# Attention with scores computed a second time by key, and one more step between the two products of the routed slots

## Chip, cores and metric

One NeuronCore of a Trainium2 chip. The time is the device time of one execution in microseconds (us); three runs of the kernel before stand below, beside one profiled execution.

## What is computed

A decoder of two layers over 16 blocks of 128 tokens with 256 features: four attentions of 16 heads with 16 features each, each followed by a residual sum and a layer norm, and three expert stages.

```python
# attention, per block: causal (1), scaled by a gate of q (2), rotary (3), on a context (4)
scores = jnp.einsum('bhqd,bhkd->bhqk', q, k) / math.sqrt(DK)
attn = jax.nn.softmax(scores, axis=-1)
out = jnp.einsum('bhqk,bhkd->bhqd', attn, v)
y = _layernorm(x + (out @ w_proj + b_proj))
# routed experts of layer 0: each token goes to one of 8, through two products
o = gelu(ln(x @ w1[e] + b1[e]) * ln_g[e] + ln_b[e]) @ w2[e] + b2[e]
```

All inputs are float32. Products that need it are made from a high and a low part (fp32r), which TensorE multiplies at the fast rate.

## The kernel before

The stages run one after the other, each in a block of its own in which every engine has its queue of instructions, written by hand with semaphores: `attention(CAUSAL)`, `experts0`, `attention(SCALED)`, `routing`, `slots`, `attention(ROTARY)`, `attention(CROSS)`, `experts1`. Results go through HBM between them.

In `attention` a step works at four blocks: p (x transposed, q, k and v made), a one step behind (parts transposed, scores, row maxima, numerators), c two behind (probabilities transposed, weighted values) and l three behind (output product, residual, norm). Twelve of the steps run in hardware loops. In a step q and k are split before transposing: `kparts`, `qhigh` and `qlow` are each transposed four times (L433, L436, L443), ScalarE and VectorE copy the keys into the diagonal blocks of `kdiag` (L414), and `scores` (L522, L523) gives 128 queries by four heads of 128 keys. VectorE takes the negated row maxima (`row_max`, L707), ScalarE the exponentials head by head with the maximum as bias (L549), TensorE transposes each of the 16 probability blocks (L529) and VectorE copies them to SBUF (L703). `weighted_values` (L538) multiplies them with v, which has a column of ones, so that the denominators come out as well (`rden`, L690). SyncE loads x and stores xo, and issues the loads for later stages (`prefetch`, L396) after the first four x loads.

GpSimd forms x plus bias (`xb`, L744), `qlow` (L747) and the reciprocal root (`rstd`, L752). At the start of the scaled stage it also fills the routed rows in HBM (L766), loads the experts' bias (L769), splits it and stores its parts; the steps begin behind that.

In `slots` 23 slots of 128 routed rows pass through four roles: x (row tile transposed), a = n-1 (first product, statistics, `hn`), c = n-2 (`hn` transposed, gelu, second product, `res`) and d = n-3 (norms, `z`, indirect store to HBM). There are four row buffers; three steps stand before the loop, and three behind it.

Of the kernel before, what the change touches and what calls it, by code (L numbers as in the profile page):

```python
# [43 lines left out]
E = 8  # L44
# [6 lines left out]
SLOTS = (TOK + E * (P - 1)) // P  # L51
UNITS = E + D // F1
# [6 lines left out]
class At:  # L59


    def __init__(self, stage, b, half, quarter):
        self.b, self.n, self.half, self.p, self.q = b, b + NB * stage, half, quarter % 2, quarter


def at(stage, b):
    return At(stage, b, b // 2, b % 4) if 0 <= b < NB else None


# [5 lines left out]


def attention_steps(eng, stage, step):


    for b in range(3):  # L80
        step(*(at(stage, b - back) for back in range(4)))
    with eng.Fori(0, (NB - 4) // 4) as j:
        for u in range(3, 7):
            step(*(At(stage, j * 4 + (u - back), j * 2 + (u - back) // 2, (u - back) % 4) for back in range(4)))
    for b in range(NB - 1, NB + 3):
        step(*(at(stage, b - back) for back in range(4)))


def program(nc, t, out):
    ctx = ExitStack()  # L90
    with ctx:
# [15 lines left out]
        routed = dram("routed_dram", [SLOTS * P, ROW])  # L107
        bias_parts = dram("bias_parts_dram", [E, 2, HID + D])
# [7 lines left out]
        QKB, VB, OTB, TB = bank[0], bank[1], bank[2], bank[3]  # L116
        SB = [bank[4], bank[5]]
        PTB = [bank[6], bank[7]]
# [4 lines left out]
        maskq = sb("maskq", [P, HG, P], BF16)  # L123
# [4 lines left out]
        v = [sb(f"v_{i}", [P, H, HP]) for i in range(2)]  # L128
# [31 lines left out]
        qkv_made = sem("qkv_made")  # L160
        qkT_made = sem("qkT_made")
        s_made = sem("s_made")
        probsT_made = sem("probsT_made")
        av_made = sem("av_made")
        o_made = sem("o_made")
        attT_made = sem("attT_made")
        proj_made = sem("proj_made")
        xT_kept = sem("xT_kept")
        probs_kept = sem("probs_kept")
        high_kept = sem("high_kept")  # L170
        qT_kept = sem("qT_kept")
        kT_kept = [sem(f"kT_kept_{i}") for i in range(2)]
        oT_kept = sem("oT_kept")
        attT_kept = sem("attT_kept")
        qk_kept = sem("qk_kept")
        klow_kept = sem("klow_kept")
        qlow_kept = sem("qlow_kept")
        v_kept = sem("v_kept")
        max_kept = sem("max_kept")
        probsT_kept = sem("probsT_kept")  # L180
        rden_done = sem("rden_done")
        att_kept = sem("att_kept")
        res_done = sem("res_done")
        ln_step = sem("ln_step")
        ln_done = sem("ln_done")
        xb_done = sem("xb_done")
        rstd_done = sem("rstd_done")
        kdiag_cleared = sem("kdiag_cleared")
        passed = sem("passed")

# [47 lines left out]
        row_loaded = sem("row_loaded")  # L238
        row_meta = sem("row_meta")
        row_sent = sem("row_sent")  # L240

        t_loaded = [sem(f"t_loaded_{i}") for i in range(4)]
        t_sent = [sem(f"t_sent_{i}") for i in range(4)]
# [43 lines left out]
        maskf = start.enter_context(nc.sbuf_tensor("maskf", [P, P], F32))  # L287
        consts = [(ident[:], t["ident"]), (maskf[:], t["maskq"]), (wqkv[:, CAUSAL], t["wqkv"][:, CAUSAL]), (wo[:, CAUSAL], t["wo"][:, CAUSAL])]
# [11 lines left out]
        with nc.Block() as block:  # L300
# [8 lines left out]
            @block.vector  # L309
            def _(dve):  # L310

                dve.wait_ge(loaded, LOADED)
                dve.tensor_copy(identb[:], ident[:])
                dve.tensor_copy(maskq[:], maskf[:].unsqueeze(1).broadcast_to([P, HG, P]))

            @block.gpsimd
            def _(pool):
# [3 lines left out]
                for i in range(2):  # L321
                    pool.memset(v[i][:], 0.0).then_inc(init, 1)
                pool.wait_ge(init, 5)
                for i in range(2):
                    pool.memset(v[i][:, :, DK:DK + 1], 1.0).then_inc(init, 1)
                pool.wait_ge(init, 7)
# [7 lines left out]

        def attention(stage, prefetch):
# [5 lines left out]

            x = [sb(f"x_{i}", [P, D]) for i in range(2)]
            cx = [sb(f"cx_{i}", [P, P]) for i in range(2)]
            xb = [sb(f"xb_{i}", [P, D]) for i in range(4)]
            xT = sb("xT", [P, KT + 1, P])

            qk = sb("qk", [P, 2, H, DK])
            kparts, qhigh, qlow = (sb(n, [P, H, 2, DK], F32R) for n in ("kparts", "qhigh", "qlow"))  # L350
            qhT, qlT = (sb(n, [P, NG, P], F32R) for n in ("qhT", "qlT"))
            kdiag = sb("kdiag", [P, NG, HG, P], F32R)
            negmax = sb("negmax", [P, NG, HG])
            probs = [sb(f"probs_{g}", [P, HG, P]) for g in range(NG)]
            probsT = [sb(f"probsT_{i}", [P, HG, P]) for i in range(2)]
# [4 lines left out]
            y = sb("y", [P, D])  # L360
# [7 lines left out]
            lin = sb("lin", [P, H])  # L368
            tanh_q = sb("tanh_q", [P, H])
            fac = sb("fac", [P, H])  # L370
            gz = sb("gz", [P, D])
            gth = sb("gth", [P, D])
            gated = sb("gated", [P, D])
            fill = sb("fill", [P, ROW])
# [3 lines left out]
            def attention_sp(sp, stage):  # L378
                src, dst = X_IN[stage], X_OUT[stage]

                def load(a):
# [4 lines left out]
                    if stage == CROSS:  # L386
                        sp.dma_start(cx[a.p][:], t["ctx"][bass.ds(a.b, 1)].rearrange("a p n -> (a p) n")).then_inc(x_loaded[a.p], 16)
# [1418 lines left out]
```

## Time and profile before

| | us |
|---|---|
| three runs, median (lowest to highest) | 1725.94 (1720.92 to 1726.95) |
| profiled execution, its own time | 1720.96 |
| its span | 1719.1 |
| TensorE, VectorE, ScalarE, GpSimd busy | 1495.5, 1192.0, 786.6, 420.0 |

The span lies 1.9 us inside the execution's own time. PE is TensorE's matmuls, PEld its weight loads, DVE VectorE, ACT ScalarE, POOL GpSimd, SPq the queue of SyncE. "Idle before" is the time an engine stood still ahead of an instruction, with what released it. A busy TensorE is not one at its peak, since matmul ends are modelled.

### The profile page before, as it was taken

The page shows a single profiled execution, that of the slowest core. Times are in us where ns is not written, and L with a number is a line of the kernel's source. Part 1 is how long each engine was busy: PE and PEld are TensorE (multiplying, and loading weights), DVE is VectorE, ACT ScalarE, POOL GpSimd, SP SyncE. Part 2 cuts the span into 40 slices and gives each one's busy share as a digit, 9 for nine tenths or more (in the row PEclk, how much of TensorE's full clock was granted, in tenths as well). Part 3 has the DMA queues.
Part 4 walks back from the last instruction along what each step waited for, and adds up shares of the span by engine and source line. Part 5 has one row for each costly group of instructions (what it writes and reads, how often), then busy time and mean ns, then how long its engine had stood idle before and what let it go on. Part 6 is the DMA issues. An engine that isn't in the chain of part 4 may idle for free. (4 is left out here: it accounts for less than half of the span.)

```text
span 1719.1 us, 32058 instructions
## 1 busy us (share of the span) xinstructions
PE 1495.5 (87%) x9738; PEld 1121.9 (65%) x9761; DVE 1192.0 (69%) x2551; ACT 786.6 (46%) x2075; POOL 420.0 (24%) x522
## 2 busy tenths in 40 slices
PE   6999979999999849999745888599997999779997
PEld 4666669998899726666542444366664677468886
DVE  4888854555454728888622777599995999757777
ACT  4676621222222127777412433477764777523332
POOL 2121131111020022232214777222111222160000
PEclk9999989999999969999857999799997999879999
DMA  5200030001000163000033221000003001010000
GB/s 171 87 23 20 16 105 25 25 12 37 12 25 0 37 256 124 19 18 18 13 134 101 57 61 44 16 20 18 24 16 122 24 31 31 18 35 1 26 13 25
DMA packets 52524, 79.97 MB, mean 47 GB/s; under 512 B 9044, under 2 KB 41813, under 8 KB 51676
## 3 DMA queue, kind: packets, MB, share of 16 engines
q1 hardware_dynamic: 48476, 66.51, 11.8%
q0 software_dynamic: 3968, 12.48, 1.9%
q8 instruction: 40, 0.66, 0.2%
q14 instruction: 40, 0.33, 0.1%
HBM read 53.93 MB, written 25.95 MB: 46 GB/s over the span
## 5 line engine op out<-in xcount | busy, mean ns | idle before, releaser
L549 ACT ACTIVATE probs<-bank,negmax 128x128 f32<-128x128 f32 x1024 | 288.3, 385 | 81.1 <-DVE negmax L707 74.9
L747 POOL TENSOR_TENSOR qlow<-qk,qhigh 128x512 fp32r<-128x512 f32 x64 | 85.1, 1330 | 531.9 <-ACT qhigh L593 531.9
L943 ACT ACTIVATE hid_high<-bank 128x512 fp32r<-128x512 f32 x128 | 76.5, 598 | 273.9 <-PE bank L897 273.9
L707 DVE TENSOR_REDUCE negmax<-bank 128x4 f32<-128x512 f32 x256 | 171.9, 685 | 33.5 <-PE bank L523 32.2
L973 DVE SCALAR_TENSOR_TENSOR hid_low<-bank,hid_high 128x512 fp32r<-128x512 f32 x128 | 87.5, 689 | 141.1 <-ACT hid_high L943 138.8
L703 DVE COPY probsT<-bank 128x512 f32<-128x512 f32 x256 | 169.4, 684 | 14.5 <-PE bank L423 12.7
L423 PE MATMUL bank<-ident,probs 128*128 128x128 f32 x1024 | 150.3, 280 | 0.0
L911 PE MATMUL bank<-wb_high,hid_high 128*128 128x256 f32 x512 | 144.3, 282 | 0.0
L913 PE MATMUL bank<-wb_high,hid_low 128*128 128x256 f32 x512 | 144.2, 282 | 0.0
L912 PE MATMUL bank<-wb_low,hid_high 128*128 128x256 f32 x512 | 144.1, 281 | 0.0
L522 PE MATMUL bank<-kdiag,qhT 128*128 128x512 f32 x256 | 131.5, 514 | 3.0 <-ACT probs L549 2.4
L423 PEld LDWEIGHTS bank<-ident,probs 128*128 128x128 f32 x1024 | 111.5, 141 | 25.4 <-issue 21.0
L538 PE MATMUL bank<-probsT,v 128*32 128x128 f32 x2048 | 99.4, 283 | 3.2 <-DVE probsT L703 1.2
L538 PEld LDWEIGHTS bank<-probsT,v 128*32 128x32 f32 x2048 | 43.1, 108 | 90.0 <-issue 63.6
L523 PE MATMUL bank<-kdiag,qlT 128*128 128x512 f32 x256 | 101.5, 397 | 0.0
L895 PE MATMUL bank<-xT_high,wa_high 128*128 128x512 f32 x256 | 101.2, 395 | 0.0
L896 PE MATMUL bank<-xT_low,wa_high 128*128 128x512 f32 x256 | 101.0, 395 | 0.0
L897 PE MATMUL bank<-xT_high,wa_low 128*128 128x512 f32 x256 | 101.0, 395 | 0.0
L477 PE MATMUL bank<-wqkv,xT 128*128 128x512 f32 x192 | 96.5, 627 | 2.8 <-ACT xT L573 2.8
L912 PEld LDWEIGHTS bank<-wb_low,hid_high 128*128 128x128 f32 x512 | 96.5, 188 | 1.3
L911 PEld LDWEIGHTS bank<-wb_high,hid_high 128*128 128x128 f32 x512 | 96.4, 188 | 1.3
L913 PEld LDWEIGHTS bank<-wb_high,hid_low 128*128 128x128 f32 x512 | 96.4, 188 | 0.0
(266 smaller groups left out, 3433.3 us busy)
## 6 DMA issues: line engine op xcount, KB each, us to landing
x_dram<-xo SPq DMA_DIRECT2D x48, 128.0 KB, 1.7
x<-x_dram SPq DMA_DIRECT2D x48, 128.0 KB, 2.0
routed_dram<-fill POOLq DMA_DIRECT2D x1, 5934.0 KB, 19.0
t_row<-routed_dram SPq DMA_DIRECT2D x23, 258.0 KB
w_raw<-in_wa SPq DMA_DIRECT2D x8, 512.0 KB, 3.5
w_raw<-in_wb SPq DMA_DIRECT2D x8, 512.0 KB, 3.5
wa<-in_wa SPq DMA_DIRECT2D x1, 4096.0 KB, 12.2
wb<-in_wb SPq DMA_DIRECT2D x1, 4096.0 KB, 23.3
```

Source lines behind the costliest of these rows:

```text
L423: ins = pe.transpose(dst[:, k * P:(k + 1) * P], src_of(k), ident[:])
L522: pe.matmul(s[:], qhT[:, g, :], kdiag[:, g], start=stage != CAUSAL, stop=False)
L523: pe.matmul(s[:], qlT[:, g, :], kdiag[:, g], start=False, stop=True).then_inc(s_made, 1)
L538: ins = pe.matmul(OTB[HP * r:HP * (r + 1), g * P:(g + 1) * P], v[c.p][:, HG * g + r, :], probsT[g % 2][:, r, :], start=True, stop=True, sk ...
L549: ins = act.activation(probs[g][:, r, :], SB[g % 2][:, r * P:(r + 1) * P], ACT.Exp, bias=negmax[:, g, r:r + 1])
L703: dve.tensor_copy(probsT[g % 2][:].rearrange("p r q -> p (r q)"), PTB[g % 2][:]).then_inc(probsT_kept, 1)
L707: dve.tensor_reduce(negmax[:, g, :], SB[g % 2][:].rearrange("p (r k) -> p r k", r=HG), AX.X, ALU.max, negate=True).then_inc(max_kept, 1)
L895: pe.matmul(z[:], wah[u][:, k, w], xTh[:, k, cols(g)], start=k == 0, stop=False)
L896: pe.matmul(z[:], wah[u][:, k, w], xTl[:, k, cols(g)], start=False, stop=False)
L911: pe.matmul(o, hidh[i % 2][:, c, w], wbh[u][:, c, :], start=c == 0, stop=False)
L912: pe.matmul(o, hidh[i % 2][:, c, w], wbl[u][:, c, :], start=False, stop=False)
L913: ins = pe.matmul(o, hidl[i % 2][:, c, w], wbh[u][:, c, :], start=False, stop=c == HC - 1)
```

## The change

Attention is rebuilt. A step now works at six blocks: p, h (one behind), a (two), c (three), l (four) and m (five), 21 steps a stage, all written out. The q and k of a block are put in one tile `raw`, transposed four times as they are, split into a high part (ScalarE) and a low part (VectorE) and stored to HBM by five DMAs (`put_parts`). SyncE loads them back in two forms, four DMAs each (`forms`): `plain` and `diag`, in which 48 partitions hold three combinations of high and low for 16 features of a head, one head in partitions 0 to 47 and one in 64 to 111. So one product of 128 rows by 256 columns gives the scores of two heads. They are made twice: by query (`scores`) for the row maxima only, and by key (`scores_by_key`), where the maxima enter the product as two more rows of `qdi`, against rows of ones (`unit`) in `kpl`. For this the 16 maxima of each query are transposed, split and put in place by four small DMAs (`put_max`). The exponential of a product by key is directly what `weighted_values` needs: ScalarE makes four instructions of 512 columns, and the transposes of probabilities and their copies go. In the causal stage each of the two products has its mask product in bf16. The rotary sum into `raw` moves from VectorE to GpSimd.

Besides: the fill of the routed rows and the bias work move from the start of the scaled stage into the causal stage (fill at step 8). The prefetches are issued by ScalarE, two in each step from step 3; `wb` is loaded in `routing`. v has four buffers, xb five, y two. At each stage's start VectorE clears four form tiles, GpSimd four.

TensorE's order in a step is: transposes of raw (h), of the output (l), of x (p), scores 0 and 1 (a), transposes of att (l), by key 0 and 1 (c), output product (l), scores 2, values 0, scores 3, q,k product (p), by key 2, values 1, by key 3, v product (p), transpose of the maxima (a), values 2 and 3.

In `slots` the second product and what follows it run one step later (roles at n, n-1, n-3, n-4), row, bias and parameter tiles have six buffers, and all 27 steps are written out.

```diff
+SLOT_BUFFERS = 6
+        parts = [dram(f"parts_dram_{i}", [P, 3, 2 * D]) for i in range(2)]
...
+            def part_rows(i, which, j):
+
+                return parts[i].rearrange("(q j d) s n -> j (d s) q n", q=4, j=2)[j][:, :, which * D:(which + 1) * D]
...
+                def put_parts(a):
...
+                    high, low = qkh[i][:].bitcast(F32), qkl[i][:].bitcast(F32)
+                    sp.wait_ge(hi_kept, a.n + 1)
+                    sp.dma_start(parts[i][:, 0, :], high).then_inc(parts_out[i], 16)
+                    sp.dma_start(parts[i][:, 2, 0:D], high[:, 0:D]).then_inc(parts_out[i], 16)
+                    sp.dma_start(parts[i][:, 1, D:2 * D], high[:, D:2 * D]).then_inc(parts_out[i], 16)
+                    sp.wait_ge(lo_kept, a.n + 1)
+                    sp.dma_start(parts[i][:, 1, 0:D], low[:, 0:D]).then_inc(parts_out[i], 16)
+                    sp.dma_start(parts[i][:, 2, D:2 * D], low[:, D:2 * D]).then_inc(parts_out[i], 16)
+
+                def forms(a, made, plain, diag, which, done):
+
+                    i = a.p
+                    sp.wait_ge(parts_out[i], 80 * (a.u + 1))
+                    if a.b >= 2:
+                        sp.wait_ge(made, 4 * a.n - 4)
+                    for j in range(2):
+                        rows = slice(64 * j, 64 * j + 48)
+                        sp.dma_start(plain[i][rows].bitcast(F32), part_rows(i, which, j)).then_inc(done[i], 16)
+                        sp.dma_start(diag[i][rows, j].bitcast(F32), part_rows(i, 1 - which, j)).then_inc(done[i], 16)
+
+                def put_max(a):
...
+                    sp.wait_ge(mTh_kept, a.n + 1)
+                    sp.wait_ge(mTl_kept, a.n + 1)
+                    for j in range(2):
+                        for k, m in enumerate((mTh, mTl)):
+                            row = 64 * j + 48 + k
+                            sp.dma_start(qdi[i][row:row + 1, j].rearrange("a q (b n) -> a (q b) n", b=2).bitcast(F32),
+                                         m[i][8 * j:8 * j + 8].bitcast(F32)).then_inc(m_put[i], 16)
...
+                for s in range(STEPS):
+                    a1, a2, a5 = at(s - 1), at(s - 2), at(s - 5)
+                    if a1:
+                        put_parts(a1)
+                    if s >= 1 and at(s + 1):
+                        load(at(s + 1))
+                    if a2:
+                        forms(a2, st_made, kpl, qdi, 1, t_form)
+                    if a1:
+                        forms(a1, s_made, qpl, kdi, 0, s_form)
+                    if a2:
+                        put_max(a2)
+                    if a5:
+                        store(a5)
...
+                        if stage == CAUSAL:
+                            pe.matmul(o, identb[:], mask[:, 0:2, :], start=True, stop=False)
+                        ins = pe.matmul(o, plain[:, q, n], diag[:, :, q, n], start=stage != CAUSAL, stop=True)
...
+                def numerators(c, g):
+                    act.wait_ge(st_made, 4 * c.n + g + 1)
+                    wait(act, av_made, 4 * c.n + g - 3)
+                    act.activation(pT[g][:].rearrange("p r q -> p (r q)"), PT[g % 2][:], ACT.Exp, scale=float(DK) ** -0.5).then_inc(pT_kept, 1)
...
+                    if s >= 3:
+                        for to, what in later[:2]:
+                            act.dma_start(to, what).then_inc(big_loaded, 16)
+                        later = later[2:]
...
+                    sp.dma_start(wb[:], t["wb1"]).then_inc(wb_loaded, 16)
+                    sp.wait_ge(wb_loaded, 16)
...
-                for n in range(3):
-                    step(*(s(n - back) for back in range(4)))
-                with eng.Fori(0, (SLOTS - 3) // 4) as j:
-                    for u in range(3, 7):
-                        step(*((j * 4 + (u - back), (u - back) % 4, j + (u - back) // 4) for back in range(4)))
-                for n in range(SLOTS, SLOTS + 3):
-                    step(*(s(n - back) for back in range(4)))
+                    return (n, n % SLOT_BUFFERS, n // SLOT_BUFFERS) if 0 <= n < SLOTS else None
+
+                for n in range(SLOTS + 4):
+                    step(*(s(n - back) for back in (0, 1, 3, 4)))
```

## Rows read from the trace of the kernel before

**Rows 1.** Windows: length; busy PE, PEld, DVE, ACT, POOL; TensorE clock; DMA share; GB/s.
```profile
9.00:224.00 215.00, 200.12 (x1450) 134.33 (x1472) 172.02 (x322) 138.24 (x401) 42.62 (x48) 0.99 0.18 57
606.00:861.00 255.00, 210.95 (x1504) 144.62 (x1504) 191.82 (x401) 155.50 (x464) 70.38 (x88) 0.92 0.20 74
1085.00:1301.00 216.00, 197.31 (x1408) 126.64 (x1408) 183.35 (x353) 141.00 (x417) 42.60 (x48) 0.96 0.06 20
1301.00:1502.00 201.00, 181.22 (x1424) 130.64 (x1424) 171.65 (x321) 137.99 (x400) 42.65 (x48) 0.95 0.14 46
```

**Rows 2.** Timeline of VectorE: two reciprocals of each attention stage (start us, us).
```profile
64.78 0.25 DVE L690 RECIPROCAL rden<-bank 128x16 f32<-128x16 f32 x1
...
174.37 0.25 DVE L690 RECIPROCAL rden<-bank 128x16 f32<-128x16 f32 x1
...
681.60 0.25 DVE L690 RECIPROCAL rden<-bank 128x16 f32<-128x16 f32 x1
...
802.30 0.25 DVE L690 RECIPROCAL rden<-bank 128x16 f32<-128x16 f32 x1
...
1141.89 0.26 DVE L690 RECIPROCAL rden<-bank 128x16 f32<-128x16 f32 x1
...
1262.82 0.26 DVE L690 RECIPROCAL rden<-bank 128x16 f32<-128x16 f32 x1
...
1352.14 0.24 DVE L690 RECIPROCAL rden<-bank 128x16 f32<-128x16 f32 x1
...
1453.93 0.24 DVE L690 RECIPROCAL rden<-bank 128x16 f32<-128x16 f32 x1
```

**Rows 3.** Timeline of one rotary step: weight loads, then matmuls.
```profile
1189.59 0.42 PEld L423 LDWEIGHTS bank<-ident,oT 128*128 128x128 f32 x4 [0.48 <-ACT oT L597]
...
1182.96 0.42 PE L538 MATMUL bank<-probsT,v 128*32 128x128 f32 x8
...
1183.81 1.88 PE L477 MATMUL bank<-wqkv,xT 128*128 128x512 f32 x4
```

**Rows 4.** Groups by line (busy us, mean ns | idle us before, its releasers).
```profile
L549 ACT ACTIVATE probs<-bank,negmax 128x128 f32<-128x128 f32 x1024 | 288.3, 385 | 81.1 <-DVE negmax L707 74.9 <-PE bank L423 6.2
...
L703 DVE COPY probsT<-bank 128x512 f32<-128x512 f32 x256 | 169.4, 684 | 14.5 <-PE bank L423 12.7
...
L564 ACT ACTIVATE qhT<-bank 128x512 fp32r<-128x512 f32 x64 | 38.6, 604 | 0.2
```

**Rows 5.** DMA issues of SyncE: timeline, then two lines' durations min/median/max.
```profile
1085.28 0.81 SPq L385 DMA_DIRECT2D x<-x_dram  x2
...
L385 SPq DMA_DIRECT2D x<-x_dram x48: 327/338/378, 606.2 to 1455.8; - x48
...
L1080 SPq DMA_DIRECT2D rows<-xr_dram x4: 401/504/1644, 861.8 to 864.5; - x4
```

**Rows 6.** The page's part 6: KB each, median us from issue to landing.
```profile
x<-x_dram SPq DMA_DIRECT2D x48, 128.0 KB, 2.0
routed_dram<-fill POOLq DMA_DIRECT2D x1, 5934.0 KB, 19.0
```

**Rows 7.** A window in which 1 KB rows are read, columns as Rows 1.
```profile
872.00:874.00 2.00, 2.00 (x18) 2.00 (x17) 0.07 (x1) 1.07 (x2) 0.00 (x0) 0.87 1.10 354
```

**Rows 8.** Timeline of the start of the scaled stage.
```profile
626.48 0.81 POOL L771 CAST biash<-bias 8x768 fp32r<-8x768 f32 x1 [16.97 <-DMA bias<-in_b]
...
631.19 1.29 POOL L747 TENSOR_TENSOR qlow<-qk,qhigh 128x512 fp32r<-128x512 f32 x1
...
632.53 0.69 PE L423 MATMUL bank<-ident,qlow 128*128 128x128 f32 x2 [15.32 <-POOL qlow L747]
```

**Rows 9.** The line of the slots' last result (first to last start us).
```profile
L1390 DVE TENSOR_SCALAR t_z<-t_w,t_mv,t_rs x23: 405/407/414, 939.6 to 1079.2; 128x256 f32<-128x256 f32 x23
```

**Rows 10.** Timeline of GpSimd in one steady slot.
```profile
998.38 1.07 POOL L1269 DMA_INDIRECT x_dram<-t_z,t_token  x1 [0.71 <-issue]
...
999.48 0.58 POOL L1275 TENSOR_TENSOR t_rs<-t_var,minus_half 128x1 f32<-128x1 f32 x1
```

More of the change, by code:

```diff
@@ L395, in attention_sp @@
-                for to, what in prefetch:
-                    sp.dma_start(to, what).then_inc(big_loaded, 16)
-                with sp.Fori(0, (NB - 4) // 2) as j:
-                    for u in range(2):
-                        load(At(stage, j * 2 + (4 + u), j + 2, u))
-                        store(At(stage, j * 2 + u, j, u))
-                for b in range(NB - 4, NB):
-                    store(at(stage, b))
-                prefetched[0] += 16 * len(prefetch)
-                wait(sp, big_loaded, prefetched[0])
+                    sp.dma_start(dst[a.b], xo[a.p][:]).then_inc(x_stored[a.p], 16)
@@ new lines, in attention_sp @@
+                load(at(0))
+                load(at(1))
+                sp.wait_ge(cleared, 6 * stage + 6)
+                for i in range(2):
+                    for j in range(2):
+                        sp.dma_start(kpl[i][64 * j + 48:64 * j + 64].rearrange("p q n -> p (q n)").bitcast(F32), unit[:]).then_inc(unit_put, 16)
+                sp.wait_ge(unit_put, 64 * (stage + 1))
+                for s in range(STEPS):
[12 more added lines that the diff above has]
+                        store(a5)
@@ L405, in attention_sp @@
+                for a in (at(NB - 1),):
+                    pass
                 for i in range(2):
                     sp.wait_ge(x_stored[i], 16 * (NB // 2) * (stage + 1) + 16)
-            def x_count(a, stage):
-                return (a.half + 1) * (32 if stage == CROSS else 16) + 16 * (NB // 2) * stage
-            def keep_kT(copy, r):
-                rows = slice(HP * r, HP * (r + 1))
-                return copy(kdiag[rows, :, r, :], QKB[rows, :].rearrange("p (g k) -> p g k", g=NG))
@@ new lines, in attention_pe @@
+                for s in range(STEPS):
+                    p, h, a, c, l = (at(s - k) for k in range(5))
+                    if h:
+                        pe.wait_ge(raw_kept, h.n + 1)
+                        transposes(QK, lambda k: raw[:, k * P:(k + 1) * P], 4, parts_made)
+                    if l:
+                        pe.wait_ge(oT_kept, l.n + 1)
+                        wait(pe, res_done, l.n)
+                        transposes(TB, lambda k: oT[:, k, :], NG, o_made)
+                    if p:
+                        pe.wait_ge(x_loaded[p.p], x_count(p))
+                        wait(pe, v_kept, p.n)
+                        if stage == CROSS:
+                            pe.transpose(XV[:, KT * P:(KT + 1) * P], cx[p.p][:], ident[:])
+                        transposes(XV, lambda k: x[p.p][:, k * P:(k + 1) * P], KT, xT_made)
+                    if a:
+                        scores(a, 0)
+                        scores(a, 1)
@@ L494, in step @@
-                    if c:
-                        weighted_values(c, 2)
-                        weighted_values(c, 3)
-                    if a:
-                        scores(a, 3)
-                    if c:
-                        pe.wait_ge(oT_kept, c.n + 1)
-                        wait(pe, res_done, c.n)
-                        transposes(TB, lambda k: oT[:, k, :], NG, o_made)
-                def product(l, w, inc):
-                    pe.wait_ge(attT_kept, l.n + 1)
-                    wait(pe, res_done, l.n)
-                    for k in range(KT):
-                        ins = pe.matmul(TR, attT[:, k, :], w[:, k, :], start=k == 0, stop=k == KT - 1)
-                    ins.then_inc(inc, 1)
```

713 lines of the change are left out of this document (353 added, 360 removed).

## Prediction

> **What bounds the kernel now.** I read the windows by stage first [rows 1]. The four attention stages take 215, 255, 216 and 201 us of the span, half of it, and TensorE is busy in 93%, 83%, 91% and 90% of them; the rest is both expert stages, routing and the slots. Next the steady pace, from the start of the reciprocal of one block to that of another nine or ten blocks later [rows 2]: 109.59 / 9 = 12.18 us a block in the causal stage, 120.70 / 9 = 13.41 in the scaled one, 120.93 / 10 = 12.09 in the rotary one and 101.79 / 9 = 11.31 in the cross one. So 16 blocks at the pace account for 195, 215, 193 and 181 us, and 20 to 40 us of each stage are its fill and drain.
>
> TensorE sets this pace. Four 128x128 transposes occupy the weight path 0.42 to 0.47 us, the four instructions of the q,k product 1.88 us, eight instructions of weighted values 0.42 us [rows 3]. A rotary block has 36 transposes (3.9), the q,k product (1.8), the v product (0.85), the output product (0.85), eight 512-column score products (about 0.24 each, 1.9) and four groups of weighted values (1.7): 11.0 of the 12.09 us. ScalarE and VectorE are close behind: softmax numerators 288.3 us / 64 = 4.5 us a block, copies of the transposed probabilities 169.4 / 64 = 2.65 [rows 4].
>
> **Attention: what goes and what comes.** Scores are computed a second time with the keys as rows, so the 16 transposes of probabilities go, with VectorE's 2.65 us of copies. The splits into high and low parts are transposed once, before the split (4 transposes in place of 12), and DMAs through HBM lay the parts out. With the 16x128 transpose of the maxima a block has 13 transposes instead of 36: 23 x 0.11 = 2.5 us off TensorE. Score products stay at 2048 columns (two sorts of 1024). In the causal stage the mask product is made twice, 0.8 us more. So TensorE's own work becomes 8.5 us rotary, 10.2 causal, 9.6 scaled and 7.7 cross. ScalarE's numerators become four 512-wide instructions at about 0.6 (a 512-wide scaled copy has 604 ns [rows 4]), 2.4 us in place of 4.5. If TensorE stayed the bound, that would be 2 to 3 us a block.
>
> It does not stay the bound, I think, because the new order has serial chains. I lay one step out with these durations, from its first transposes.
> - The output transposes wait for ScalarE's copy of the last values (0.6): 0.4 us of stall. Then high copy 0.6, low part 0.69 [rows 4], reciprocal 0.25 [rows 2] and attention 0.42 stand in series before the transposes of attention: 0.95 more. Numerators of group 0 (0.6) and the copy of attT (0.4) stand before the output product: 0.9 more. TensorE's loop is 8.5 + 2.25 = 10.7 us in a rotary step.
> - The maxima chain crosses the step: from the first product by key to the v product TensorE and ScalarE need 6.7 us (0.3 + 0.6 + 0.4 + 0.1, then 5.3 of products), v copy, high and low part of the maxima 1.0, then four DMAs. SyncE issues one after the other at 0.47 us (two x loads occupy it 0.81 [rows 5]) and an x load lands 2.0 us after its issue [rows 6]: 3 x 0.47 + 2.0 + 0.1 = 3.5. The next step's first product by key waits for them: 11.2 us.
> - In the rotary stage raw is made by rotation on VectorE (1.6) and an addition on GpSimd. For the latter the nearest row is GpSimd's 128x512 subtraction, 1.29 us [rows 8]. The q,k product ends 8.2 us into the step: 8.2 + 0.1 + 1.6 + 1.4 = 11.3.
> - SyncE issues 5 stores of parts, 8 loads of forms, 4 of maxima, a load and a store: 19 x 0.47 = 8.9 us (9.4 in the cross stage). The bytes are 0.77 MB out and 1.54 MB back a block; rows of 1 KB moved at 354 GB/s at full DMA share [rows 7], so 6.5 us. Both are under the pace, but the forms must follow the stores' landing.
>
> I take 11.5 us for rotary. Scaled: two tanh copies and gate products enter both loops, 12.0 by the maxima chain and 12.6 by TensorE; I take 12.8. Cross: products 0.85 us shorter, 10.0; SyncE's 9.4 and the form landings leave little room, I take 10.4. Causal: masks in six places of the chain add 1.3, 12.3; and ScalarE now issues the 27 prefetches, two a step in 14 steps, right before the copy of the high part, on the chain: 2 x 0.47. I take 13.0. Against [rows 2], times 16: causal +13, scaled -10, rotary -9, cross -15, sum -21 us.
>
> **Ends of the stages.** There are 21 steps instead of 19, and the first block must pass the HBM trips alone. Block 0 alone, with the durations above: 11.6 us until the forms are cleared and the unit rows landed, 8 for parts out and back, 5 for scores and maxima, 4 for their DMAs, 8 for products by key: the first full step begins at 36.5. After twelve full steps block 15 needs 9.5 for its parts, 14.5 for scores, maxima and products by key, 5.5 to its statistics, 3 to the store. That is 69 + 12 paces (73 + 12 scaled, for the gate). A stage is 16 paces plus its ends, so the ends are 17, 22, 23 and 27 us. Before they are, from [rows 1, 2]: 215 - 195 = 20, 255 - 215 = 40, 216 - 193 = 23, 201 - 181 = 20. The scaled stage's 40 holds a stall: GpSimd waits 16.97 us for a 24 KB bias load that is queued behind the 5.9 MB fill, and TensorE stands 15.3 us for qlow behind it [rows 8]. The fill and the bias now lie in the causal stage, long before their use: 15 us gained. Net of ends: causal -3, scaled -3 and the stall -15, rotary 0, cross +7 (together -14). The fill (19.0 us to landing [rows 6]) and 7 MB of prefetch now share the DMA engines with the forms; I add +8 in causal, +3 scaled (wa, 4 MB), +2 cross. Nothing of it could be hidden below 0, and the fill's whole 19 us is the upper bound. Clearing of the larger forms (four on VectorE for one before) lies beside the x load and the first products; +1 for the second mask's load at the start. wb moves into routing, where its 4 MB, 12 us at the rate of [rows 7], lie beside the chain of small VectorE instructions. Sum: -14 + 8 + 3 + 2 + 1 = 0.
>
> **Slots.** The pace is (1079.2 - 939.6) / 22 = 6.35 us [rows 9]. It goes round VectorE and GpSimd: variance, reciprocal root, 0.71 us before the indirect DMA, 1.07 for it, the second root 0.03 us after its end [rows 10], for which VectorE's next instruction waits. VectorE does not wait for TensorE in this loop. The extra step between the products gives TensorE slack it does not need, six buffers feed loads that are not late, and the loop is unchanged. I cost one more partial step at +3 us; the bounds are +1 (written out, the 0.71 us before the indirect DMA may shrink) and +6 (a whole slot).
>
> Total: -21 + 0 + 3 = -18 on the profiled execution's own 1720.96 us, so 1703. The median of the runs shown is 5 us higher, 1725.94, so I say 1708.
>
> **Rivals.**
> A, as worked: 1708, with 1690 to 1730 as its own range. Chance 0.43.
> B, the trips through HBM set the pace. If one of these DMAs takes 0.6 us to issue (the loads of 512 rows of 1 KB took 0.40 to 1.64 [rows 5]) and lands in 2.5 us, the maxima chain is 0.9 us longer and SyncE needs 11.4 to 12.0 us a step: 13.9, 13.7, 12.4 and 12.2 us. That is 16 x 4.5 = +72 on A: 1775 to 1780. It decides for slower from 16 x 4d > 27 us, d = 0.4 us more a step. For it speaks that all four stages have it at every block; against, that the x load's issue was 0.34 us in the median and 0.38 at most [rows 5]. The Trainium skill, DMA: Bandwidth & Descriptors, section Latency and other measured facts, has HBM access at 0.2 us on average and 2 us at high load, which is this mechanism; no row here shows a landing beside a DMA share of 60%. Chance 0.27.
> C, the stalls I summed fill each other: paces 12.1, 12.2, 11.2, 9.9, sum 2.3 us lower, 16 x 2.3 = 37: 1671. For it: the kernel before loses only 1.1 us a block to such waits. Chance 0.19.
> D, the rebuilt attention does not do what its lighter TensorE promises in any stage (paces equal to before) and only the fill's stall goes: -15 + 16 of added ends and contention: 1727. Chance 0.11.
>
> **How the numbers follow.** About 0.5%, 9 us, is what a measurement of this kernel can tell. A gives faster 0.60, same 0.28, slower 0.12 of its 0.43; B slower 0.24, same 0.03; C faster 0.19; D same 0.07 and 0.02 to either side. Together faster 0.47, same 0.22, slower 0.31. The range reaches from a little below C, since its paces may reach TensorE's loop, to B: 1660 to 1778.
>
> **What the profile would show.** Right: the reciprocals of the steady blocks 13.0, 12.8, 11.5 and 10.4 us apart; the transposes of attention and the first product by key waiting about 1 us each; DMA share near 0.6 in attention; no long wait of TensorE at the start of the scaled stage; slots at 6.3 us. Wrong: TensorE waiting on forms (B, SyncE's queue without gaps), or TensorE without waits (C). What would make it wrong most: the issue time of a 192-descriptor DMA, which four stages pay 19 times a block.

## The result, and the profile after

The changed kernel takes 1989.26 us (median of four runs, 1984.36 to 1990.46) against 1725.91 us: ratio 1.153, 95% interval 1.150 to 1.156. It is 263 us slower, where the forecast said 18 us faster; the time lies far above the range. The profiled execution took 1984.36 us with a span of 1982.5 us.

The windows of the four attention stages, columns as in [rows 1]:

```profile
9.00:319.00 310.00, 212.19 (x1424) 138.51 (x1424) 115.25 (x250) 71.43 (x147) 33.37 (x47) 0.82 0.85 183
700.00:988.00 288.00, 214.82 (x1264) 137.19 (x1264) 137.29 (x308) 90.15 (x224) 48.69 (x70) 0.80 0.76 163
1212.00:1488.00 276.00, 196.80 (x1168) 128.79 (x1168) 123.23 (x260) 75.01 (x161) 45.18 (x54) 0.77 0.81 155
1488.00:1768.00 280.00, 184.97 (x1184) 132.16 (x1184) 118.08 (x244) 70.09 (x144) 25.43 (x38) 0.74 0.83 170
```

They sum to 1154 us, [rows 1] to 887: the whole loss is here (+267). TensorE's busy time is about that of [rows 1], spread over longer stages and at a granted clock of 0.74 to 0.82 instead of 0.92 to 0.99. VectorE fell from 172-192 to 115-137 us, ScalarE from 138-156 to 70-90: the change did take their work away. The DMA share went from 0.06-0.20 to 0.76-0.85, and that at only 155 to 183 GB/s, where [rows 7] has 354 at a full share.

VectorE's reciprocals of the rotary stage, as in [rows 2], of blocks 3 and 8 to 12 (counted from 0):

```profile
1304.92 0.25 DVE L712 RECIPROCAL rden<-bank 128x16 f32<-128x16 f32 x1
...
1379.64 0.25 DVE L712 RECIPROCAL rden<-bank 128x16 f32<-128x16 f32 x1
1391.70 0.25 DVE L712 RECIPROCAL rden<-bank 128x16 f32<-128x16 f32 x1
1410.94 0.25 DVE L712 RECIPROCAL rden<-bank 128x16 f32<-128x16 f32 x1
1423.00 0.25 DVE L712 RECIPROCAL rden<-bank 128x16 f32<-128x16 f32 x1
1441.91 0.25 DVE L712 RECIPROCAL rden<-bank 128x16 f32<-128x16 f32 x1
```

The mean of the nine steps from block 3 to block 12 is 137.0 / 9 = 15.22 us. The first five of them take 14.0 to 15.6 us each, and the last four alternate: 12.06, 19.24, 12.06, 18.91. The short steps are 0.6 us above the forecast's 11.5. So the chains were nearly rightly sized, and something stands in the way in the other steps. TensorE's matmuls show it, here the waits and the q,k products of two steps:

```profile
1363.10 0.38 PE L459 MATMUL bank<-ident,x 128*128 128x128 f32 x2
1365.85 0.74 PE L476 MATMUL bank<-k_diag,q_plain 128*128 128x256 f32 x4 [2.37 <-DMA k_diag<-parts_dram]
...
1371.71 3.22 PE L547 MATMUL bank<-wqkv,xT 128*128 128x512 f32 x4
...
1380.40 0.74 PE L476 MATMUL bank<-k_diag,q_plain 128*128 128x256 f32 x4 [1.32 <-DMA k_diag<-parts_dram]
...
1385.10 1.88 PE L547 MATMUL bank<-wqkv,xT 128*128 128x512 f32 x4
```

In the first step TensorE waits 2.37 us for the diagonal keys, and the q,k product that follows takes 3.22 us. Between 1.88 us at 2.4 GHz [rows 3] and 3.78 us at 1.2 GHz (a row further down) that is a product mostly at the lower clock. In the next step, with a shorter wait, it has its 1.88 us again. Two groups of part 5 carry the waits: 124.3 us of the program ahead of the products by query (`k_diag`), and 20.7 ahead of those by key. Parts 3 and 6 say what the transfers take:

```profile
L476 PE MATMUL bank<-k_diag,q_plain 128*128 128x256 f32 x512 | 165.2, 429 | 124.3 <-DMA k_diag<-parts_dram 123.2
...
L476 PE MATMUL bank<-q_diag,k_plain 128*128 128x256 f32 x512 | 152.3, 398 | 20.7 <-issue 20.5
```

```profile
q1 hardware_dynamic: 200572, 203.73, 48.9%
```

```profile
q_plain<-parts_dram SPq DMA_DIRECT2D x128, 192.0 KB, 6.7
k_diag<-parts_dram SPq DMA_DIRECT2D x128, 192.0 KB, 7.4
k_plain<-parts_dram SPq DMA_DIRECT2D x128, 192.0 KB, 4.9
q_diag<-parts_dram SPq DMA_DIRECT2D x128, 192.0 KB, 5.5
parts_dram<-qk_high SPq DMA_DIRECT2D x64, 256.0 KB, 2.2
```

A form lands 4.9 to 7.4 us after its issue, a store of parts 2.2. SyncE's queue keeps 16 DMA engines busy for 48.9% of 1982.5 = 969 us, mostly in the four stages. The nine steady rotary steps alone, in a window with the columns of [rows 1]:

```profile
1304.92:1441.91 136.99, 103.11 (x659) 70.08 (x659) 65.86 (x146) 41.22 (x89) 21.55 (x26) 0.81 0.90 173
```

The DMA engines are busy for 0.90 x 15.22 = 13.7 us of each step; in the steady cross steps it is 0.94 x 15.15 = 14.2. The forecast had 6.5 us for the 2.3 MB of parts and forms, which are all but 0.26 MB of a block's bytes.

Two smaller groups: a transfer of maxima occupies SyncE 0.635 us, not 0.47, and the slots run as before (137.9 / 22 = 6.27 us against 6.35 in [rows 9]).

```profile
L423 SPq DMA_DIRECT2D q_diag<-max_high x128: 623/635/1578, 40.2 to 1748.9; - x128
```

```profile
L1412 DVE TENSOR_SCALAR t_z<-t_w,t_mv,t_rs x23: 405/407/414, 1068.5 to 1206.4; 128x256 f32<-128x256 f32 x23
```

### The profile page after: what moved, and what is told of

Its sections match the earlier page's. It is cut to its first block and busy times, and to the rows that moved or that the text cites. A ratio compares the mean times of both kernels' runs of the same rounds, so it can differ in the third digit from the quotient of the medians.

```text
span 1982.5 us, 27368 instructions
## 1 busy us (share of the span) xinstructions
PE 1510.1 (76%) x8992; PEld 1124.5 (57%) x8992; DVE 960.2 (48%) x2212; ACT 519.0 (26%) x1069; POOL 374.5 (19%) x502
## 3 DMA queue, kind: packets, MB, share of 16 engines
q1 hardware_dynamic: 200572, 203.73, 48.9%
## 5 line engine op out<-in xcount | busy, mean ns | idle before, releaser
L579 ACT ACTIVATE probsT<-bank 128x512 f32<-128x512 f32 x256 | 153.6, 601 | 590.9 <-PE bank L476 590.4
L476 PE MATMUL bank<-k_diag,q_plain 128*128 128x256 f32 x512 | 165.2, 429 | 124.3 <-DMA k_diag<-parts_dram 123.2
L476 PEld LDWEIGHTS bank<-k_diag,q_plain 128*128 128x128 f32 x512 | 114.7, 262 | 159.3 <-DMA k_diag<-parts_dram 132.5
L476 PE MATMUL bank<-q_diag,k_plain 128*128 128x256 f32 x512 | 152.3, 398 | 20.7 <-issue 20.5
L795 POOL TENSOR_TENSOR rstd<-var,minus_half 128x1 f32<-128x1 f32 x64 | 35.2, 549 | 702.2 <-DVE var L685 702.2
L476 PEld LDWEIGHTS bank<-q_diag,k_plain 128*128 128x128 f32 x512 | 102.4, 237 | 56.5 <-issue 55.2
L465 PE MATMUL bank<-wo,attT 128*128 128x256 f32 x256 | 105.3, 552 | 23.0 <-ACT attT L599 21.5
L547 PE MATMUL bank<-wqkv,xT 128*128 128x512 f32 x192 | 113.4, 722 | 5.0 <-DVE qk_low L707 3.6
L501 PE MATMUL bank<-probsT,v 128*32 128x128 f32 x2048 | 112.6, 311 | 2.0 <-ACT probsT L579 1.7
L465 PEld LDWEIGHTS bank<-wo,attT 128*128 128x128 f32 x256 | 60.7, 263 | 47.4 <-ACT attT L599 34.9
```

The costliest lines, as they stand in the source:

```text
L465: ins = pe.matmul(TR, attT[:, k, :], w[:, k, :], start=k == 0, stop=k == KT - 1)
L476: ins = pe.matmul(o, plain[:, q, n], diag[:, :, q, n], start=stage != CAUSAL, stop=True)
L501: ins = pe.matmul(OTB[HP * r:HP * (r + 1), g * P:(g + 1) * P], v[c.b % 4][:, HG * g + r, :], pT[g][:, r, :], start=True, stop=True, skip_g ...
L547: ins = pe.matmul(QK[:], xT[:, k, :], wqkv[:, stage, k, 0:2 * D], start=k == 0, stop=k == KT - 1)
L579: act.activation(pT[g][:].rearrange("p r q -> p (r q)"), PT[g % 2][:], ACT.Exp, scale=float(DK) ** -0.5).then_inc(pT_kept, 1)
```

## The experiments

All edits are to the changed kernel unless said otherwise. Single runs stand beside a kernel before of 1722.5 (m1 to e3), 1720.5 (e4 to e7) and 1720.2 us (the rest). The paces are means over nine steps, from block 3 to block 12, as above; the causal ones hold the two steps that the fill lengthens. e1 to e9 are one run each, so differences of some 10 us mean little: four runs of the changed kernel lie 6 us apart.

| | us | causal | scaled | rotary | cross |
|---|---|---|---|---|---|
| forecast | 1708 | 13.0 | 12.8 | 11.5 | 10.4 |
| before | 1725.9 | 12.18 | 13.41 | 12.09 | 11.31 |
| after | 1989.3 | 17.21 | 14.74 | 15.22 | 15.15 |
| e1 quarter of the form bytes | 1854.7 | 14.76 | 14.09 | 13.37 | 11.84 |
| e2 forms from two queues | 1937.7 | 15.90 | 15.01 | 13.87 | 14.20 |
| e3 no maxima transfers | 1904.8 | 15.93 | 14.08 | 13.67 | 14.13 |
| e4 unused products | 1981.1 | 16.92 | 13.97 | 15.68 | 15.82 |
| e5 as e1, unused products | 1805.0 | 14.54 | 13.68 | 12.05 | 11.34 |
| e6 as e1 and e3 | 1761.9 | 13.48 | 14.11 | 11.32 | 9.83 |
| e7 forms across the halves | 1888.4 | 15.07 | 14.10 | 13.58 | 13.54 |
| e8 as e6, unused products | 1746.7 | 14.00 | 13.67 | 11.47 | 10.33 |
| e9 plain forms across | 1944.6 | 16.09 | 14.30 | 14.64 | 14.67 |

**The transfers by themselves (m1).** A kernel of DMAs alone: sections of 3.1 MB, each waited for, nothing else running. It computes nothing and returns zeros. "own" writes 48 partitions from 0 or 64 on, as the forms do, "mid" partitions 40 to 87, "flatsrc" reads contiguous rows.

```diff
+section("own", [(dst(n, 64 * j), part_rows(r, which ^ k, j)) for n, (r, which, k, j) in enumerate(order)])
+section("mid", [(dst(n, 40), part_rows(n // 8, n % 2, (n // 2) % 2)) for n in range(16)])
+section("flatsrc", [(dst(n, 64 * ((n // 2) % 2)), fs[0:48]) for n in range(16)])
+section("all", [(tiles[n // 4][:, (n % 4) * D:(n % 4 + 1) * D], flat_src[0:P]) for n in range(24)])
```

> A kernel of DMAs only; it leaves the whole computation out and writes zeros. Each section issues 16 copies of 192 KB (48 partitions x 4 rows of 1 KB, 3.1 MB) and waits for all. Sections in order: own (as the forms do it: two to partitions 0 to 47, two to 64 to 111), alternate (the halves in turn), mid (same source, to partitions 40 to 87), flatsrc (consecutive rows of HBM, to the own partitions), all (24 copies of 128 rows of 1 KB to 128 partitions), put (12 stores of 128 rows), both (12 copies to 64 partitions of one half), queues (the own source, one half issued by SyncE, the other by ScalarE). Theory place (the rate hangs on which partitions are written): own and flatsrc about 180 GB/s, so 17 us; mid and queues 10 us, all 9 us. Theory source (rows of 1 KB 6 KB apart, or just written): own, mid, alternate and queues 17 us, flatsrc and all 9 us. Theory issue (0.45 us for each): every section 16 x 0.45 + 2 = 9 us.

Windows of six of its sections (length; busy POOL; TensorE clock; DMA share; GB/s): own, alternating halves, mid, contiguous source, loads of 128 KB into all partitions ("all"), and two queues at once, SyncE to one half and ScalarE to the other.

```profile
22.95:42.38 19.43, 0.00 (x0) 1.00 0.99 162
42.38:60.47 18.09, 0.00 (x0) 1.00 0.95 174
60.47:74.27 13.80, 0.00 (x0) 1.00 0.89 228
74.27:94.50 20.23, 0.00 (x0) 1.00 0.91 156
94.50:108.74 14.24, 0.00 (x0) 1.00 0.73 222
132.57:146.71 14.14, 0.00 (x0) 1.00 0.94 223
```

With nothing beside them the form loads run at 162 GB/s. A contiguous source does not help (156); 48 partitions that lie on both sides of the middle do (228). So here the place written sets the rate, and not the pattern read. The order is that of the theory of place, though own, mid and the two queues took 2 to 4 us more than it gave them. The section "all" fits no theory: 14.24 us for the expected 9, at a DMA share of only 0.73. Its loads are of 128 KB, while those around [rows 7], at 354 GB/s, are four of 512 KB and one of 2 MB; whether the size makes that difference is not shown.

The Trainium skill, SBUF — State Buffer, section Door 1: The DMA port swizzle (why `[64,N]` ≈ `[32,N]`), has each partition on one of 16 ports by bits of its number, 27.2 GB/s a port: 48 partitions of one half then lie on eight ports, four of them twice as full, an estimate of 6/8 x 218 = 163 GB/s. The 162 agrees. Partitions 40 to 87 lie evenly on twelve ports by that table, an estimate of 12 x 27.2 = 326 GB/s; 228 was measured, so there the measurement decides. The Trainium skill, SBUF — State Buffer, section Can I just issue two DMAs to hit both halves?, has two concurrent DMAs, one to each half, at 6% over a single one, and says that issuing from several engines does not help. Alternating the halves in one queue gained 7% here, two queues 38%, so for two queues the measurement decides.

**The bytes (e1).** Each form load brings one of the four groups of heads; the scores of the others are not the reference's. Issues, waits and instructions stay.

```diff
-sp.dma_start(plain[i][rows].bitcast(F32), part_rows(i, which, j)).then_inc(done[i], 16)
-sp.dma_start(diag[i][rows, j].bitcast(F32), part_rows(i, 1 - which, j)).then_inc(done[i], 16)
+sp.dma_start(plain[i][rows, 0:1].bitcast(F32), part_rows(i, which, j)[:, 0:1]).then_inc(done[i], 16)
+sp.dma_start(diag[i][rows, j, 0:1].bitcast(F32), part_rows(i, 1 - which, j)[:, 0:1]).then_inc(done[i], 16)
```

> The changed kernel with forms that carry only the first of the four row groups: the same DMAs and waits, a quarter of the bytes (0.38 MB in place of 1.54 MB a block); scores of the other heads are of zeros. Theory bandwidth: the pace falls from 14.6 us to the chains of issue and TensorE, 11 to 12 us, and the time to 1989 - 64 x 3 = 1790 or below, to 1740 if the clock comes back to 2.4 GHz too. Theory issue and landing (rival B): the DMAs are as many and as serial as before, the time stays above 1930.

1854.7 us, 135 less, between the bands of the two theories (1790 or below, above 1930). Forms land in 1.8 to 1.9 us, and the rotary and cross steps of 18 to 19 us are gone. Half of the loss is bytes. What is left has a clock of 0.82 to 0.88, seen in e5.

**Two queues (e2).** ScalarE issues the loads of the second half, so that both halves are written at once.

```diff
+if a:
+    forms(act, a, st_made, kpl, qdi, 1, t_form, 1)
+if h:
+    forms(act, h, s_made, qpl, kdi, 0, s_form, 1)
```

> The changed kernel with the forms of the upper half (partitions 64 to 111) issued by ScalarE, those of the lower by SyncE. Same bytes, same rows. Theory place: both halves are written at once, so the landing falls from 7 to 4 or 5 us and the time by 100 to 200 us, to 1800 to 1890. Theory source: landing as before, 1989 within 30 us. Theory issue: SyncE is rid of 4 issues of 19 a step, 1.8 us, but ScalarE takes them up; 1930 to 1960.

1937.7 us, 52 less; forms still land in 3.7 to 7.6 us. That lies in the band of the theory of issue (1930 to 1960) and short of that of place (1800 to 1890), so this run does not tell the two apart; m1, e7 and e9 do.

**The maxima (e3).** The four transfers a block go, and what waits for them; the products by key then lack the maxima.

```diff
-if a2:
-    put_max(a2)
...
-pe.wait_ge(m_put[c.p], 64 * (c.u + 1))
```

> The changed kernel without the four DMAs of maxima and the waits for them (the maxima are left out of the second scores). Theory bandwidth: nearly nothing, 1970 to 1990, as the maxima chain lies beside the forms. Prediction's maxima chain: if it is on the path, 1 us a block, 1920.

1904.8 us, 84 less, where the theory of bandwidth had 1970 to 1990 and that of the maxima chain 1920. The shortest steps of the causal, rotary and cross stages fall from 12.8, 12.1 and 11.0 to 12.1, 11.0 and 9.8 us, and that of the scaled stage stays at 13.2. So in those three the maxima's transfers stood in the longest loop. SyncE takes 0.635 us to issue each of them where the forecast had 0.47.

They also cost in a second way, which the forecast did not have. In the program's order SyncE issues the four transfers ahead of the next block's stores of parts, so their wait and their issue hold the stores back. In the steady rotary steps SyncE waited 36.7 us for the low part of the maxima, in nine waits. The first store of parts left 1.4 to 1.7 us after the reciprocal of its step, and in e3 0.6 us before it to 0.6 us after it. No run separates the two ways.

With the maxima's transfers gone the DMA engines are full. The nine steady cross steps of e3:

```profile
1520.44:1647.61 127.17, 94.22 (x667) 70.10 (x667) 62.71 (x136) 39.26 (x81) 10.51 (x17) 0.80 1.00 195
```

At a DMA share of 1.00 the pace is 14.13 us. That is what the bytes of a block cost by themselves; the changed kernel's 15.15 holds about 1 us more.

**Keeping TensorE busy (e4, e5).** Products that nobody reads, ahead of the waits.

```diff
+def keep_busy(n):
+    for _ in range(n):
+        pe.matmul(OTB[:, 0:P], identb[:], maskq[:, 0, :], start=True, stop=True)
```

> The changed kernel, with products that nobody uses (128x128 by 128 columns in bf16, into a bank that only TensorE holds at that point) on TensorE: 20 ahead of the first product by query and 8 ahead of the first product by key, in every attention step. They take some 0.06 to 0.09 us each, 1.7 to 2.5 us a step, where TensorE now waits 1.3 to 2.4 us for the diagonal keys. Theory CLOCK (the waits for forms lower the granted clock to 1.2 GHz, and the half clock stretches the q,k product from 1.88 to 3.22 us and makes the step late): granted clock above 0.9 in attention, alternate steps of 18 to 19 us shrink to 14 to 16, time 1880 to 1940. Rival SYMPTOM (the steps are set by the landing of forms and maxima, a slower TensorE only fills time that it would wait): the clock rises but the steps do not shrink, time 1980 to 2010, and where a step is TensorE's own it costs 64 x 2 = 130 us at most.

> As e1_quarter_bytes (each form load brings a quarter of its bytes, so scores are not those of the reference), with such unused products: 6 ahead of the wait for att, 8 ahead of the first product by key, 6 ahead of the wait for its transpose, in places where TensorE waits 0.7 to 0.85 us each. Against 1854.7 us of that kernel. CLOCK: attention at 0.95 or more instead of 0.82 to 0.88, steps go to 12.8, 13.2, 12.1 and 11.0 us throughout: 1800 to 1825. SYMPTOM: 1850 to 1885, the clock higher and the steps not shorter.

On the full kernel (e4) the clock of the rotary stage rises from 0.77 to 0.83 and nothing is gained: 1981.1 us, 8 less, the rotary and cross paces longer by 0.5 and 0.7. That is the outcome of the rival (1980 to 2010, the clock higher and the steps not shorter). There the half clock is a symptom; the transfers set the pace. On the kernel with a quarter of the bytes (e5) it is a cause: 1805.0 us, 50 less, in the predicted band. The q,k product of a rotary step without and with the unused products:

```profile
1288.99 2.51 PE L547 MATMUL bank<-wqkv,xT 128*128 128x512 f32 x4
```

```profile
1274.92 1.88 PE L554 MATMUL bank<-wqkv,xT 128*128 128x512 f32 x4
```

The windows of that stage say the same, 0.83 and 0.95 of the clock:

```profile
1158.00:1408.00 250.00, 184.90 (x1173) 118.92 (x1174) 125.50 (x262) 75.42 (x162) 49.60 (x59) 0.83 0.32 97
```

```profile
1141.00:1368.00 227.00, 177.53 (x1489) 122.98 (x1490) 122.83 (x261) 74.97 (x161) 47.68 (x57) 0.95 0.35 107
```

Steps of 13.6 us became steps of 12.0 to 12.1. Without the unused products the loop has three waits of 0.7 to 0.85 us each, and loses 1.5 us more because its products then run at the lower clock.

**What adds up (e6, e8).**

> Both removals at once: a quarter of the bytes in each form load, and no transfer of the maxima (the products by key then lack them; both change the scores). What is left is TensorE's loop, the casts and SyncE's 15 issues. If the two losses are separate terms of one sum (134 us and 84 us so far): 1989 - 134 - 84 = 1770 and steady steps of 12.1, 12.8, 11.0 and 9.8 us. If the maxima's transfers hurt only because they queue behind the forms' bytes, taking both away gives less: 1820 to 1850. The forecast had this loop at 13.0 (with masks and prefetch), 12.6, 10.7 and 10.0 us.

> The kernel of e6_quarter_no_maxima (a quarter of the form bytes, no transfer of the maxima, so its scores are not the reference's) with the unused products of e5_quarter_busy. Nothing of the three named losses is left then: bytes, maxima, half clock. Theory LOOP (what stays is TensorE's loop with its waits, and the start and end of a stage): 1725 to 1750, steady steps 12.1, 12.8, 11.0, 9.8 us, so even this is not faster than the kernel before, because a stage still needs some 45 us to its first reciprocal and 35 to 40 us after its last full step. Rival C of the forecast (with the trips through HBM free, the lighter TensorE pays): 1671 to 1700.

e6 is e1 and e3 together: 1761.9 us against 1770 for two separate terms. e8 adds the unused products: 1746.7, in the band of the theory of the loop. Taken from run to run that is 135 us for the bytes, 93 for the maxima and 15 for the unused products. The last is not in the steady steps, whose paces add up to 49.5 us in e8 and 48.7 in e6, and it is one run against one. 27 us above the kernel before are still there with almost no trip left to wait for. e6 shows the rebuilt loop bare: its most frequent steps are 12.1, 11.0 and 9.8 us in the causal, rotary and cross stages, and 13.2 at the least in the scaled one. Even bare it is level with [rows 2] (sum of the paces 48.7 against 49.0), so the 41 us that e6 is longer than the kernel before lie outside the steady steps. The forecast's rival C (1671) is out by 76 us.

**The place in the kernel (e7, e9).** e7: the same number of loads with the same 192 KB and descriptors, each into partitions 16 to 111 for two groups of heads. The diagonal form is then no diagonal, and the exponentials are scaled towards 1. e9 does it for the plain forms alone, and computes what the changed kernel computes.

```diff
-return parts[i].rearrange("(q j d) s n -> j (d s) q n", q=4, j=2)[j][:, :, which * D:(which + 1) * D]
+return parts[i].rearrange("(q r) s n -> (r s) q n", q=4)[:, 2 * j:2 * j + 2, which * D:(which + 1) * D]
...
-rows = slice(64 * j, 64 * j + 48)
+rows, some = slice(16, 112), slice(2 * j, 2 * j + 2)
```

> The same number of form loads, 192 KB and 192 descriptors each, but each writes 96 partitions (16 to 111) for two of the four groups of heads, where the changed kernel's writes 48 partitions of one half for all four. The diagonal form is then not diagonal and the exponentials are scaled to near 1, so the attention is not the reference's; every instruction and its size stay. Theory PLACE (a transfer into 48 partitions of one half runs at 155 to 175 GB/s, into partitions on both sides of the middle at 228): the loads of 1.54 MB a block take 6.8 us where they take 9.5, forms land in 3.5 to 5 us instead of 5 to 7.4, time 1900 to 1945. Rival TOTAL (the transfers out, the loads and the prefetches together are limited by the queues' engines or HBM, wherever they write): DMA share and landings as they were, time 1975 to 1995.

> The changed kernel with the same results: the plain forms of both heads are brought into partitions 16 to 111, 96 of them by each of two loads (two groups of heads each), where the changed kernel fills 0 to 47 and 64 to 111 by separate loads; the diagonal forms still go into 48 partitions each, at 16 to 63 and 64 to 111. Half of e7_across_halves' change, so half of its 101 us: 1989 - 50 = 1939 if place acts load by load. If a load into 48 partitions holds up those beside it in the queue, less: 1960 to 1980.

e7: 1888.4 us, 101 less, at equal bytes, a little more than the theory of place gave (1900 to 1945). Landings and the queue's share:

```profile
q1 hardware_dynamic: 200572, 203.73, 36.6%
```

```profile
q_plain<-parts_dram SPq DMA_DIRECT2D x128, 192.0 KB, 4.2
k_diag<-parts_dram SPq DMA_DIRECT2D x128, 192.0 KB, 4.5
k_plain<-parts_dram SPq DMA_DIRECT2D x128, 192.0 KB, 3.4
```

36.6% of 1886.6 is 690 us of engine time for the 203.73 MB that took 969. e9: 1944.6 us, 45 less, about half, as expected. So place accounts for some 100 us at unchanged bytes, of the 135 that taking most of the bytes away gave.

**The slots alone (e10), and the kernel before with its stall taken out (v1).** Both edit the kernel before. e10 takes the slots' part of the change (offsets 0, 1, 3, 4, six buffers, written out). v1 moves one transfer:

```diff
-                    pool.dma_start(routed.rearrange("(s p) r -> p s r", p=P),
-                                   fill[:].unsqueeze(1).broadcast_to([P, SLOTS, ROW])).then_inc(filled, 16)
                     pool.dma_start(bias[:], t["b12"]).then_inc(bias_loaded, 16)
...
                         pool.dma_start(bias_parts[:, i, :], part[:].bitcast(F32)).then_inc(bias_stored, 16)
+                    pool.dma_start(routed.rearrange("(s p) r -> p s r", p=P),
+                                   fill[:].unsqueeze(1).broadcast_to([P, SLOTS, ROW])).then_inc(filled, 16)
```

> The kernel before with the slots' part of the change alone (one more step between the products, six buffers, 27 steps written out). The forecast had +3 us (bounds +1 and +6); in the traces the stage takes 167.3 us against 166.4, pace 6.27 against 6.35 and one step more: +1 us, ratio 1.0005. Rival: the written-out steps load more instructions and cost 3 us or more beside a full DMA queue.

> The kernel before, with the fill's transfer moved behind the bias load, its split and its stores at the start of the scaled stage; nothing else. The bias then lands in some 2 us and TensorE's stall of 15.3 us goes. Theory: 15 us less, 1711, ratio 0.991. Rival (the fill, now issued behind, holds up the x loads and the stores of the first blocks instead): 1720 to 1727.

e10: 1727.60 us over twelve runs against 1720.22 over seventeen, ratio 1.0035, interval 1.0021 to 1.0049: 6 to 7 us slower, at the forecast's upper bound and not the 1 us expected before the run. Its pace is (1084.5 - 946.4) / 22 = 6.28 us. From the first row load to the last result it takes 161.4 us, before 160.3: the added step costs 1 us net. Another 3.7 us lie between the last reciprocal of the scaled stage and the first row load (75.1 against 71.5 us), in routing, which is unchanged. There 16 gate products (L1069, L1070) ran at 0.5 of the clock in this profile:

```profile
869.92 1.92 PE L1069 MATMUL bank<-wlog,r_xinT 128*128 128x8 f32 x16
```

```profile
871.10 3.42 PE L1070 MATMUL bank<-wlog,r_xinT 128*128 128x8 f32 x16
```

The first is the kernel before, the second e10. Whether the slots' edit brings that about, or one profile happened to, is not settled.

v1: 1706.47 us against 1720.22, ratio 0.9929, interval 0.9904 to 0.9955. That is under 1%, yet clear of the noise, and faster than both kernels. The stall of [rows 8] is gone, as GpSimd's rows show:

```profile
611.37 0.81 POOL L768 CAST biash<-bias 8x768 fp32r<-8x768 f32 x1 [1.57 <-DMA bias<-in_b]
...
615.40 1.56 POOL L774 DMA_DIRECT2D routed_dram<-fill  x1
...
618.43 1.28 POOL L747 TENSOR_TENSOR qlow<-qk,qhigh 128x512 fp32r<-128x512 f32 x1 [0.72 <-ACT qhigh L593]
```

The wait fell from 16.97 to 1.57 us, and the steps of the stage keep 13.42 us beside the fill.

## Why the prediction was wrong

**The step that failed** is the one on the bytes: "rows of 1 KB moved at 354 GB/s at full DMA share [rows 7], so 6.5 us". That row was of loads of 512 KB and 2 MB into all partitions. The forms go by 192 KB into 48 partitions of one half, at 162 GB/s with nothing beside them (m1). So a block's eight loads take 9.7 us, half of the 19.43 of the section "own". With its stores a block needs about 14 us of DMA time: 13.7 measured in the steady rotary steps, 14.2 in the cross ones, and 14.13 in e3, where the engines are full. That became the bound in place of TensorE, together with the maxima: the pace is 15.2 us in both the rotary and the cross stage, whose TensorE work differs by a microsecond. e1 (bytes away, -135 us) and e7 (same bytes elsewhere, -101 us) show it from two sides. The place explains the step from 162 to 228 GB/s; what lies between 228 and 354 stays open.

**Rival B named the right resource with the wrong price.** Trips through HBM do set the pace, by rate more than by issue. The form loads' issue was 0.44 us in the median, as forecast; B's 2.5 us of landing is 4.9 to 7.4. Of its signs, TensorE waited on forms, but SyncE's queue had gaps. With B's terms the kernel would have ended at 1780.

**The chains nearly held, and that was not enough.** The forecast was 13.0, 12.8, 11.5 and 10.4 us; the shortest steps of the changed kernel are 12.8, 13.2, 12.1 and 11.0. Their sum is 49.1 against 47.7 forecast and 49.0 before. So even with every step at its shortest the 21 us that the forecast had from the paces would have been nothing. In e1 the waits of the forecast's chains stand bare: 0.84 us at the transposes of attention, 0.84 at the first product by key and 0.72 at the output product, for about 1 each. TensorE's work did become lighter: in the steady cross steps it was busy 98.16 / 9 = 10.9 us a block before and 76.91 / 9 = 8.5 in e6, both at a granted clock of 1.00. VectorE's and ScalarE's relief was there too. One count in the forecast is off without consequence: the traces have 4096 score columns a block before and after (512 products of 256 columns of each sort over 64 blocks), where it wrote 2048.

**The clock was left out.** The forecast summed durations at 2.4 GHz for a TensorE that would, by its own sum, stand still several times a step. With the bytes away that omission is 50 us (e5).

**The ends were 28 us a stage too short.** The rotary stage lasts 276.3 us from its first load (1212.40) to that of the next stage (1488.72). The first reciprocal comes after 48.0 us, forecast 38.4 (36.5 and 1.9 from the step's start); twelve steps take 181.6, forecast 138; the rest takes 46.8, forecast 30.6. At the start the first form product waits for its data until 23.8 us after the stage's first load, where 19.6 was forecast, and block 0's product runs at half clock:

```profile
1215.67 3.78 PE L547 MATMUL bank<-wqkv,xT 128*128 128x512 f32 x4 [0.46 <-ACT xT L593]
...
1236.23 1.22 PE L476 MATMUL bank<-k_diag,q_plain 128*128 128x256 f32 x4 [2.97 <-DMA k_diag<-parts_dram]
```

```profile
1457.61 1.22 PE L476 MATMUL bank<-k_diag,q_plain 128*128 128x256 f32 x4 [4.93 <-DMA k_diag<-parts_dram]
```

The last row is in the run-down, where nothing else fills a wait of 4.93 us. Over four stages the twelve steps account for 12 x 14.6 = 175 us of the miss, where 14.6 is the sum of the four paces' errors, and the ends for the other 113 of 288. The rest of the program was 7 us shorter than the sum.

**What else was right.** The scaled stage's stall went, with 15 us in the forecast; done alone (v1) it is worth 12 to 14. Two causal steps beside the fill took 20.6 and 25.2 us where the seven others of the nine have a mean of 15.6, so 15 us for the 8 of the forecast and below its bound of 19. The slots kept their pace.

## What to carry to other kernels

Price a transfer by a row that writes the same partitions in pieces of the same size, not by the best rate in the trace: here the same bytes cost 19.4 or 13.8 us by where they land. Where a change trades engine work for transfers, compare the bytes of a block at that rate with the block's pace before adding up any chain. Look at what stands ahead of a transfer in its queue, too: taking four small ones a block out of it, with the waits for them, gave 84 us here. A loop in which TensorE will stand still several times a step is costed with its products at the lower clock as well.

## What the runs showed of the hardware

- DMAs of 192 KB into 48 partitions (m1): 162 GB/s at 0 or 64, 228 at 40 to 87, 156 at 0 or 64 from a contiguous source. Two queues writing one half each: 223 together.
- A transfer of one row from eight partitions (4 KB) occupies SyncE 0.635 us, a form of 192 KB 0.44.
- Products that nobody reads made a kernel 50 us faster (e5, granted clock of the rotary stage from 0.83 to 0.95), and hardly changed the one that transfers bound (e4, 8 us, from 0.77 to 0.83).
